# Value halves side by side in one product, layer norm's small steps on VectorE, and new instruction orders in a graph attention layer

### Which function is being tuned?

```python
normed = _layernorm(hidden, g1, b1)
q, k, v = (normed @ Wq + bq), (normed @ Wk + bk), (normed @ Wv + bv)   # split into 8 heads of 32
logits = jnp.einsum('bhnd,bhmd->bhnm', q, k) / math.sqrt(Hd)
logits = logits + (2.0 * adj - 1.0)
weights = jax.nn.softmax(logits, axis=-1)
weights = weights * (0.25 + 0.75 * adj)
weights = weights / jnp.maximum(weights.sum(axis=-1, keepdims=True), 1e-06)
attended = jnp.einsum('bhnm,bhmd->bhnd', weights, v)
hidden = hidden + attended @ Wo + bo
h2 = _layernorm(hidden, g2, b2)
ff = jax.nn.gelu(h2 @ Wf1 + bf1, approximate=False) @ Wf2 + bf2
return hidden + ff
```

### Which lines change?

The high and low halves of the values move into one tile with 66 columns per head: 32 high halves, the sum column, a zero, 32 low halves. For 7 of the 8 heads one product of 66 columns takes the place of the two products with `p_hi`; the eighth keeps two, because the bank has 512 columns. The products with the low halves then stand beside the others in `mixed`, and VectorE scales them by the reciprocal and adds them to the result (`scale_lower`, `add_lower`). Of layer norm's four small steps, only the power stays on GpSimd; VectorE adds epsilon and makes the offset in one step. Half of the `h_lo` steps (4 of 8 per unit) go from GpSimd to VectorE in the loop; all of the loop's `att_lo` steps and three of its four `norm_lo` steps per unit stand on GpSimd. The orders on all engines, and the banks that each step uses, are written anew.

```diff
-    VW = HD + 2
+    VW = 2 * HD + 2
+    WIDE = H - 1
-        v = sb("v_hi", [P, U, H, VW], F16), sb("v_lo", [P, U, H, VW], F16)
+        v = sb("v", [P, U, H, VW], F16)
...
             def inv_std(k, u):
-                pool.tensor_tensor(minus_mean[k][:, :], mv[k][:, :, 0], minus_one[:, :], ALU.mult)
-                pool.tensor_tensor(var_eps[k][:, :], mv[k][:, :, 1], eps[:, :], ALU.add).then_inc(eps_added[k], 1)
-                pool.wait_ge(eps_added[k], u + 1)
-                pool.tensor_tensor(rstd[k][:, :], var_eps[k][:, :], minus_half[:, :], ALU.pow)\
-                    .then_inc(rstd_ready[k], 1)
-                pool.wait_ge(rstd_ready[k], u + 1)
-                pool.tensor_tensor(offset[k][:, :], minus_mean[k][:, :], rstd[k][:, :], ALU.mult)\
-                    .then_inc(offset_ready[k], 1)
+                pool.tensor_tensor(rstd[k][:, :], var_eps[k][:, :], minus_half[:, :], ALU.pow).then_inc(rstd_ready[k], 1)
...
             def mix_values(u, j):
                 s = j % 2
-                v_hi, v_lo = v
                 for n in range(H):
                     cols, h = chunk(n), head_of(n)
-                    accumulate(mixed[:, h * VW:h * VW + HD + 1],
-                               [(p_hi[s][:, cols], v_hi[:, j, h, 0:HD + 1]), (p_hi[s][:, cols], v_lo[:, j, h, 0:HD + 1]),
-                                (p_lo[s][:, cols], v_hi[:, j, h, 0:HD + 1])])
+                    at, values = h * VW, v[:, j, h, :]
+                    if h < WIDE:
+                        pe.matmul(mixed[:, at:at + VW], p_hi[s][:, cols], values, start=True, stop=False,
+                                  skip_group_check=True)
+                    else:
+                        pe.matmul(mixed[:, at:at + HD + 2], p_hi[s][:, cols], values[:, 0:HD + 2], start=True, stop=False,
+                                  skip_group_check=True)
+                        pe.matmul(mixed[:, at:at + HD], p_hi[s][:, cols], values[:, HD + 2:VW], start=False, stop=False,
+                                  skip_group_check=True)
+                    pe.matmul(mixed[:, at:at + HD + 1], p_lo[s][:, cols], values[:, 0:HD + 1], start=False, stop=True,
+                              skip_group_check=True)
...
+            def add_eps(k, u):
+                dve.tensor_tensor(var_eps[k][:, :], mv[k][:, :, 1], eps[:, :], ALU.add).then_inc(eps_added[k], 1)
+
+            def offset_of(k, u):
+                dve.scalar_tensor_tensor(offset[k][:, :], mv[k][:, :, 0], -1.0, rstd[k][:, :], ALU.mult, ALU.mult)\
+                    .then_inc(offset_ready[k], 1)
...
+            lower = mixed[:, 0:WIDE * VW].rearrange("p (h d) -> p h d", d=VW)[:, :, HD + 2:VW]
+
+            def scale_lower(u, j):
+                dve.tensor_tensor(lower, lower, recip[:, 0:WIDE].unsqueeze(2).to_broadcast([P, WIDE, HD]), ALU.mult)                    .then_inc(lower_scaled, 1)
+
+            def add_lower(u, j):
+                h = att[:, j, 0:WIDE * HD].rearrange("p (h d) -> p h d", d=HD)
+                dve.tensor_tensor(h, lower, h, ALU.add).then_inc(att_summed, 1)
...
             def iteration(i):     # TensorE, as one example of the new orders
-                pe.wait_ge(att_ready, i * 4 - 23)
+                pe.wait_ge(out_ready, i * 2 - 15)
+                pe.wait_ge(nT_ready[0][1], i * 16 - 80)
+                pe.wait_ge(nT_ready[0][0], i * 16 - 80)
+                qk_piece(i - 5, 0, flex[0])
+                qk_piece(i - 5, 1, flex[2])
+                pe.wait_ge(att_summed, i * 4 - 23)
                 pe.wait_ge(p_lo_ready, i * 4 - 22)
                 mix_values(i - 6, 1)
...
```

More of the change, by code:

```diff
@@ L561, in val_lo_part @@
             def val_lo_part(u, m):
-                hi, lo = [v[k][:, 2 * m:2 * m + 2, :, 0:HD].rearrange("p b h d -> p (b h) d") for k in range(2)]
+                hi, lo = [v[:, 2 * m:2 * m + 2, :, at:at + HD].rearrange("p b h d -> p (b h) d") for at in (0, HD + 2)]
                 pool.tensor_tensor(lo, v32[m][:, :, :].rearrange("p b (h d) -> p (b h) d", d=HD), hi, ALU.subtract)\
@@ L612, in opening @@
                 att_lo(0, 0)
+                pool.wait_ge(att_T_hi, 2)
+                pool.wait_ge(aT_ready[1], 16)
+                att_lo(0, 1)
+                pool.wait_ge(norm_hi_ready[0], 5)
+                pool.wait_ge(nT_ready[0][1], 32)
+                norm_lo(0, 3, 0)
+                val_lo_part(1, 0)
                 add_bias(0, 2)
-                val_lo_part(1, 0)
                 pool.wait_ge(p_hi_ready, 5)
                 p_lo_part(1, 0)
+                pool.wait_ge(eps_added[1], 1)
+                inv_std(1, 0)
                 val_lo_part(1, 1)
@@ L791, in closing @@
-            def closing():
-                pool.wait_ge(moments[1], 11)
-                inv_std(1, 10)
+                add_bias(1, 2)
+            def iteration(i):
+                pool.wait_ge(p_hi_ready, i * 4 - 23)
+                p_lo_part(i - 6, 0)
+                pool.wait_ge(eps_added[1], i - 6)
+                inv_std(1, i - 7)
+                pool.wait_ge(val_hi, i * 2 - 10)
+                val_lo_part(i - 6, 1)
+                pool.wait_ge(p_hi_ready, i * 4 - 22)
+                p_lo_part(i - 6, 1)
+                pool.wait_ge(norm_hi_ready[1], i * 2 - 15)
+                norm_lo(1, i - 7, 0)
+                pool.wait_ge(norm_hi_ready[1], i * 2 - 14)
+                norm_lo(1, i - 7, 1)
+                pool.wait_ge(p_hi_ready, i * 4 - 21)
+                p_lo_part(i - 6, 2)
+                pool.wait_ge(att_T_hi, i * 2 - 11)
+                att_lo(i - 6, 0)
+                pool.wait_ge(p_hi_ready, i * 4 - 20)
+                p_lo_part(i - 6, 3)
+                add_bias(0, i - 5)
+                pool.wait_ge(eps_added[0], i - 2)
+                inv_std(0, i - 3)
+                pool.wait_ge(h_hi_ready, i * 8 - 53)
+                h_lo_part(i - 7, 2)
+                pool.wait_ge(h_hi_ready, i * 8 - 52)
+                h_lo_part(i - 7, 3)
+                norm_lo(0, i - 4, 0)
+                pool.wait_ge(att_T_hi, i * 2 - 10)
+                pool.wait_ge(aT_ready[1], i * 32 - 176)
+                att_lo(i - 6, 1)
+                pool.wait_ge(h_hi_ready, i * 8 - 49)
+                h_lo_part(i - 7, 6)
+                pool.wait_ge(h_hi_ready, i * 8 - 48)
+                h_lo_part(i - 7, 7)
+                val_lo_part(i - 5, 0)
+                add_bias(1, i - 7)
@@ new lines, in closing @@
+            def closing():
+                pool.wait_ge(p_hi_ready, 41)
+                p_lo_part(10, 0)
+                pool.wait_ge(eps_added[1], 10)
+                inv_std(1, 9)
+                pool.wait_ge(p_hi_ready, 42)
+                p_lo_part(10, 1)
+                val_lo_part(10, 1)
+                pool.wait_ge(norm_hi_ready[1], 17)
+                norm_lo(1, 9, 0)
+                pool.wait_ge(norm_hi_ready[1], 18)
+                norm_lo(1, 9, 1)
+                pool.wait_ge(p_hi_ready, 43)
+                p_lo_part(10, 2)
+                pool.wait_ge(eps_added[0], 14)
+                inv_std(0, 13)
+                pool.wait_ge(p_hi_ready, 44)
+                p_lo_part(10, 3)
+                add_bias(1, 9)
+                pool.wait_ge(h_hi_ready, 75)
+                h_lo_part(9, 2)
+                pool.wait_ge(att_T_hi, 21)
+                att_lo(10, 0)
+                norm_lo(0, 12, 0)
+                h_lo_part(9, 3)
+                pool.wait_ge(att_T_hi, 22)
+                pool.wait_ge(aT_ready[1], 336)
+                att_lo(10, 1)
+                val_lo_part(11, 0)
+                pool.wait_ge(h_hi_ready, 79)
+                h_lo_part(9, 6)
+                pool.wait_ge(h_hi_ready, 80)
+                h_lo_part(9, 7)
@@ L794, in closing @@
                 pool.wait_ge(p_hi_ready, 45)
                 p_lo_part(11, 0)
-                val_lo_part(11, 0)
+                pool.wait_ge(eps_added[1], 11)
+                inv_std(1, 10)
+                pool.wait_ge(p_hi_ready, 46)
+                p_lo_part(11, 1)
+                add_bias(0, 11)
+                pool.wait_ge(norm_hi_ready[1], 19)
+                norm_lo(1, 10, 0)
+                pool.wait_ge(norm_hi_ready[1], 20)
+                norm_lo(1, 10, 1)
                 pool.wait_ge(val_hi, 24)
@@ L821, in closing @@
-                h_lo_part(10, 4)
-                pool.wait_ge(h_hi_ready, 86)
-                h_lo_part(10, 5)
+                norm_lo(0, 13, 0)
+                pool.wait_ge(att_T_hi, 24)
+                pool.wait_ge(aT_ready[1], 368)
+                att_lo(11, 1)
                 pool.wait_ge(h_hi_ready, 87)
                 h_lo_part(10, 6)
+                inv_std(0, 14)
                 pool.wait_ge(h_hi_ready, 88)
                 h_lo_part(10, 7)
-                pool.wait_ge(moments[1], 12)
@@ L835, in closing @@
+                norm_lo(1, 11, 0)
+                pool.wait_ge(norm_hi_ready[1], 22)
+                norm_lo(1, 11, 1)
                 pool.wait_ge(p_hi_ready, 51)
```

(160 more changed lines are left out.)

3580 lines of the change are left out of this document (1811 added, 1769 removed).

### What does the profiler show before the change?

The page is one execution under the profiler, slowest core; times in us unless marked ns, Lnnn a source line. Parts: engine busy times, 40 slices in busy tenths (PEclk is TensorE's granted clock), DMA queues, the critical chain, the costliest instruction groups (busy, mean ns, idle before and its releaser), DMA issues.

```text
span 666.5 us, 19894 instructions
## 1 busy us (share of the span) xinstructions
PE 633.8 (95%) x8228; PEld 443.7 (67%) x8228; DVE 498.1 (75%) x878; ACT 530.5 (80%) x841; POOL 516.8 (78%) x424
## 2 busy tenths in 40 slices
PE   5887799999999999999999999899999999999997
PEld 4654467576767758576776858576676767668655
DVE  5888897687888878788878888678787767767310
ACT  5677789788898889889898888888896798778661
POOL 2476689979888797988879797785978966786943
PEclk9987899999999999999999999999999999999999
DMA  8515042233342432323243333336502324311230
GB/s 214 173 50 112 1 81 65 62 84 95 91 64 73 95 77 50 79 75 75 71 94 79 73 68 79 56 73 81 97 18 48 65 48 84 55 41 33 64 95 32
DMA packets 129340, 49.52 MB, mean 74 GB/s; under 512 B 102016, under 2 KB 129024, under 8 KB 129280
## 3 DMA queue, kind: packets, MB, share of 16 engines
q1 hardware_dynamic: 128464, 47.87, 33.6%
q10 hardware_dynamic: 816, 0.79, 0.4%
HBM read 16.13 MB, written 8.39 MB: 37 GB/s over the span
## 4 chain that ended last, share of the span: by engine, by line
PE 49%; POOL 23%; issue 11%; ACT 8%; DMA 4%; DVE 3%; SPq 2%; POOLq 0%; DVEq 0%; ACTq 0%
PE flex L2028 27%; PE flex L2146 12%; POOL h_lo L580 7%; POOL p_lo L568 5%; PE mixed L2028 3%; POOL rstd L549 3%; POOL v_lo L563 2%; POOL minus_mean L546 2%; ACT nrm L1002 2%; PE logit L2106 2%; DMA nT_lo<-n_lo 2%; POOL hid L558 1%; POOL var_eps L547 1%; DMA aT_lo<-a_lo 1%; PE mixed L2016 1%
## 5 line engine op out<-in xcount | busy, mean ns | idle before, releaser
L568 POOL TENSOR_TENSOR p_lo<-p,p_hi 128x1024 f16<-128x1024 f32 x64 | 139.0, 2173 | 68.4 <-ACT p_hi L1037 68.2
L580 POOL TENSOR_TENSOR h_lo<-h,h_hi 128x512 f16<-128x512 f32 x128 | 147.8, 1174 | 39.2 <-ACT h_hi L1047 35.4
L2146 PE MATMUL flex<-wf_hi,h_hi 128*128 128x256 f16 x512 | 139.7, 273 | 1.2 <-ACT h L1043 0.8
L2146 PE MATMUL flex<-wf_hi,h_lo 128*128 128x256 f16 x512 | 139.5, 273 | 0.0
L2146 PE MATMUL flex<-wf_lo,h_hi 128*128 128x256 f16 x512 | 139.5, 273 | 0.0
L1043 ACT ACTIVATE h<-flex,bias_folded 128x512 f32<-128x512 f32 x128 | 87.5, 686 | 38.1 <-PE flex L2028 30.7
L2028 PE MATMUL flex<-nT_hi,wf_hi 128*128 128x512 f16 x256 | 97.2, 380 | 4.0 <-DMA nT_lo<-n_lo 3.6
L2028 PE MATMUL flex<-nT_hi,wf_lo 128*128 128x512 f16 x256 | 97.0, 379 | 0.0
L2028 PE MATMUL flex<-nT_lo,wf_hi 128*128 128x512 f16 x256 | 97.0, 379 | 0.0
L3043 DVE TENSOR_TENSOR p<-e,weight 128x1024 f32<-128x1024 f32 x64 | 84.2, 1331 | 3.7 <-ACT e L1034 3.6
L3038 DVE TENSOR_TENSOR e<-logit,adjT 128x1024 f32<-128x1024 f32 x64 | 76.6, 1214 | 9.8 <-PE logit L2106 9.2
(11 more groups left out here) (123 smaller groups left out, 1619.9 us busy)
## 6 DMA issues: line engine op xcount, KB each, us to landing
hid<-in_x SPq DMA_DIRECT2D x16, 512.0 KB, 4.0
out<-hid SPq DMA_DIRECT2D x32, 256.0 KB, 2.3
adj_sb<-in_adj SPq DMA_DIRECT2D x16, 256.0 KB, 3.0
h_hi<-in_L_gnn_Wf SPq DMA_DIRECT2D x1, 1024.0 KB, 8.9
h_lo<-in_L_gnn_Wf SPq DMA_DIRECT2D x1, 1024.0 KB, 11.2
aT_hi<-a_hi SPq DMA_TRANSPOSE x32, 2.4
aT_lo<-a_lo SPq DMA_TRANSPOSE x32, 2.4
nT_lo<-n_lo SPq DMA_TRANSPOSE x30, 3.1
```

The costliest lines, as they stand in the source:

```text
L568: pool.tensor_tensor(p_lo[s][:, :], p32[s][:, :], p_hi[s][:, :], ALU.subtract).then_inc(p_lo_ready, 1)
L580: pool.tensor_tensor(h_lo[:, f, :], h32[:, f % 4, :], h_hi[:, f, :], ALU.subtract).then_inc(h_lo_pool, 1)
L2146: mm = pe.matmul(dst[:, jj * D:(jj + 1) * D], lhs, rhs, start=(f == 0 and n == 0), stop=(f == FC - 1 and n == 2))
```

### How fast was the old version?

| | before |
|---|---|
| median of 3 runs | 665.72 us |
| the profiled execution: its own time / its span | 668.27 us / 666.5 us |
| TensorE matmul busy | 633.8 us (95%), 8228 instructions |
| VectorE busy | 498.1 us (75%), 878 instructions |
| ScalarE busy | 530.5 us (80%), 841 instructions |
| GpSimd busy | 516.8 us (78%), 424 instructions |
| chain that ended last | PE 49%, POOL 23%, issue 11%, ACT 8%, DMA 4%, DVE 3% |

### Faster or slower?

The edit cost 3.1% of the run time.

The changed kernel takes 688.78 us, the median of 4 runs (686.85 to 690.58), against 665.55 us for the kernel before beside it: a ratio of 1.0314, with a 95% interval of 1.0277 to 1.0352. It is slower by 3%. The two profiled executions differ by 19.9 us (686.4 - 666.5), less than the medians' 23.2, since the one of the kernel before, at 668.27 us, was 2.7 us above its median. Their mean granted TensorE clock is 0.985 after and 0.986 before, so the clock does not make this difference.

The account below looks back on a forecast made before the run. The prediction took TensorE to bound the kernel where the change acts: 665.7 us, less 10 for the wide product, plus 1.5 of waits, gave about 657 us, with a range of 645 to 671 us.

Parts of the forecast that it names:

- TensorE bounds the middle and the wide product takes about 10 us off it: Two middle windows, TensorE busy 80.00 of 80 us: dropping 448 products saves 11.2 us, less 448 x 3 ns.
- VectorE gets 4.4 us more per unit and stands at about 37 of 39 us: Loop: scale and add steps 54 us, `h_lo` 61, about 40 given back; VectorE was put at 33 us per unit.
- Layer norm's chain loses two of GpSimd's steps and so gets shorter: Layer norm: its chain loses two GpSimd steps; GpSimd gets lighter by two to three us per unit.
- The new order hides most of VectorE's load and gives back one or two microseconds: Whole kernel: VectorE's load mostly hides behind TensorE's other products; one or two us return in waits, 1.5 in the sum.
- The other side: Every unit: TensorE waits 1.5 us for late VectorE, 24 us over 16 units against 10 gained; slower by over 0.3%: 0.23.

### Why it became slower, and where the prediction failed

The main cause is the new orders, with the banks and the places of the low-half steps that go with them, which were tried only together. With the other two parts of the change undone, the 24 products back and layer norm's small steps on GpSimd, the kernel still took 682.71 us against 666.39, a ratio of 1.0242 of the 1.0314 measured. The second cause is the small steps of layer norm on VectorE together with the wide product's two steps there: with the small steps alone back on GpSimd the kernel took 678.48 us, 10.3 us less than the changed kernel (about 9 by the ratios). Without the wide product the small steps cost nothing that shows: 683.19 us with them on VectorE, 682.71 with them on GpSimd. The wide product by itself is not a cause: alone, in the orders of before, it gave 668.43 us against 666.97, a ratio of 1.0016.

Of the 19.9 us between the two traces, 9.2 are lost in the opening, which the new orders delay, and 8.8 in the five units from 5 to 10. In the loop the loss goes through VectorE steps that are drawn out beside a GpSimd instruction: in the changed kernel `var_eps`, 2.17 us instead of 0.15. When only the new orders were left, VectorE's product `p` (the softmax weights of a graph, 1024 elements a partition) was drawn out in its place, 3.38 us instead of 1.22, once in every unit of 39.1 us. With the wide product in and the small steps back on GpSimd, the one loop unit in which `p` was not drawn out took 37.6 us and its neighbours 38.7 and 38.8; before the change a unit took 38.2. So the new orders harm the loop at least in part by what they let run side by side; that rests on one unit of one execution.

What stays open: no run separates the orders from the banks and from the low-half steps that changed engines. The run of the orders alone also had some 160 one-column steps on VectorE that neither kernel has, 0.15 to 0.16 us each, so part of its 16.3 us may be theirs, in the loop above all, and the small steps' part would be larger by as much. In the opening there is less room for doubt: the first row maximum starts at 32.25 us in that run, 32.42 in the changed kernel and 22.93 before, while with the wide product alone in the old orders it starts at 22.33. Swapping one bias addition with one power on GpSimd in the opening gave 4.3 us back by the medians (684.52 us, from times of 682.34 to 688.39) and moved the first row maximum by 2.5 us; what makes the rest of the opening's delay stays open.

- *TensorE bounds the middle and the wide product takes about 10 us off it.* Nearly right in size, wrong in effect. In the changed kernel a head's two products start 55.7 ns apart from the next head's (seven heads from 313.31 to 313.70 us) where three of 25 ns were 75; over 7 heads and 64 mixes that is 8.6 us. The wide product takes about 31 ns of the 55.7, not the 28 foretold; the 0.43 ns a column behind the 28 is 0.11 us over 256 columns and not a slope between two widths. But the time ends earlier only if TensorE stays the bound, and even alone in the old orders the product did not bring the 10 us: the five middle units took 189.2 us instead of 191.1, the whole kernel 668.43 for 666.97, and TensorE's idle time rose from 32.7 to 40.9 us. In the changed kernel TensorE went from 80.0 to 75.9 busy us of 80, and taking the wide product out made the kernel faster, 683.19 us for 688.78. With the small steps off VectorE the sign turned again: 678.48 us with the wide product, 682.71 without.
- *VectorE gets 4.4 us more per unit and stands at about 37 of 39 us.* The scale and add steps (49.7 us for 54 foretold) and the moved `h_lo` steps (55.5 for 61) were sized rightly, and the steps that left gave back 46 us for about 40. The sum left out the two small steps that come to VectorE. They were only counted as a relief of layer norm's chain, yet they took 55.5 us, 0.89 and 0.84 us each, as much as all `h_lo` steps. VectorE's busy time rose by 94.5 us, and in the loop by about 6 us a unit: from 66.4 of 80 us, 31.7 per unit of 38.2 us, to 75.5 of 80, 37.8 per unit of 40.0. That the level of 37 us nearly came true is luck: the start was taken as 33 us, for a unit of 40 us that took 38.2, and the addition was too small by about as much. On the chain of waits in the loop the two small steps are 2.17 and 0.95 us of every unit.
- *Layer norm's chain loses two of GpSimd's steps and so gets shorter.* It did not. On VectorE the small steps stand in a full queue, and in the loop are then held beside GpSimd's instruction: `var_eps` from 329.77 to 331.94 us, beside a bias addition that ended at 331.91. ScalarE waited 24.1 us for the offset where it had waited 14.5.
- *The new order hides most of VectorE's load and gives back one or two microseconds.* This is the step that failed most. For 1.5 us of waits foretold, the new orders alone cost 16.3 us, with the 24 products back and the small steps on GpSimd. It assumed of the orders that they would do no harm, and nothing in the rows of before said so. In the opening they put a power behind a bias addition that waits for a transfer, and VectorE's and TensorE's work behind that; in the loop, when the orders stood alone, one product `p` per unit was drawn out beside a bias addition, and the transfer that TensorE needed came late behind it.
- *The other side: VectorE answers late, 1.5 us a unit, about 680 us.* The mechanism is there in the loop and is larger: TensorE is idle for 4.1 of 80 us, about 2.05 us a unit, and a unit grew by 1.8 us, from 38.2 to 40.0, though the product's saving is in it. It was given no opening, and the opening was another 9.2 us.

One behaviour stands behind the small steps. In the loop of the changed kernel `var_eps`, which reads and writes SBUF, ended with the GpSimd instruction beside it, and it did so too when it read one tensor and a constant instead of two tensors (means of 911 and 894 ns, shortest 154 and 150). A one-column reciprocal put in its place took 0.16 us in the mean. The Trainium skill, in "SBUF — State Buffer", section "Who interferes with whom", says that VectorE and GpSimd share a pair of SBUF ports that one of them holds for a whole instruction, and that VectorE asks for it with two SBUF inputs, or with an operation such as `tensor_scalar` in a two-port mode. The traces agree for both forms: the longest of each took 2.18 us, beside an addition on GpSimd of 2.35.

### What carries over to other kernels?

Before small steps move to another engine, price them by what they wait for there: a four-element step cost 0.15 us alone and 0.89 us in the mean beside a busy neighbour, and 2.17 us where it lay on the chain. A saving on the bounding engine counts only while it stays the bound, and the same product gained 4.2 us with the small steps off VectorE and cost 5.6 with them on it. New orders are a change of their own: read the in-order queues of the opening for a step that waits on a transfer with needed work behind it, and the loop for VectorE steps that begin just behind a long GpSimd instruction, and price them before the arithmetic.

### What did the runs show of the hardware?

The hold works both ways. In the changed kernel GpSimd's power on four elements mostly takes 1.02 us, but took 1.93 us from 312.56, beside a VectorE product with two SBUF tensors from 312.40 to 313.61 us:

```profile
312.40 1.21 DVE L3067 TENSOR_TENSOR p<-e,weight 128x1024 f32<-128x1024 f32 x1
```

```profile
312.56 1.93 POOL L556 TENSOR_TENSOR rstd<-var_eps,minus_half 128x4 f32<-128x4 f32 x1
```

The small steps were held before the change too, on GpSimd's side: there `var_eps` took 0.51 us and the offset 0.37 us in the mean, where the shortest offset took 0.20. Moving them did not free them; it moved the hold to the engine that was about to be full. A small shift in the start turned it round: VectorE's product `p` took 3.38 us when it began 0.05 us after a bias addition of 2.35 us on GpSimd (301.82 and 301.77 us, with the new orders alone); where both began at 304.72 us, with the small steps back on GpSimd, `p` took 1.22 us and the addition 3.44.
